# Destination scores spread over the partitions by DMA through DRAM, in a two-layer graph-attention kernel

**Trace summary.** One profiled execution on the slowest core, in us unless ns is written; L12 is line 12 of the kernel. 1 busy time (PEld: TensorE's weight loads), 2 busy tenths in 40 slices (PEclk: granted clock), 3 DMA queues, 4 the chain that ended last, 5 costly groups with the idle time before them and its releaser, 6 DMA issues.

```text
span 1022.1 us, 17098 instructions
## 1 busy us (share of the span) xinstructions
PE 949.8 (93%) x6016; PEld 807.7 (79%) x6016; DVE 747.7 (73%) x2016; ACT 790.8 (77%) x1633; POOL 436.3 (43%) x318
## 2 busy tenths in 40 slices
PE   1568989999999999999999999999999999999984
PEld 1345978889788888978798887978888897989873
DVE  4648676777869687786968778696877778495843
ACT  0358797879789787978978797896979789687862
POOL 1015263361807346280725527171543718172801
PEclk9779999999999999999999999999999999999997
DMA  6011010102010020201002020100202000000001
GB/s 216 0 63 63 8 55 1 63 1 84 1 63 21 1 83 2 83 1 63 21 1 84 1 83 1 69 16 7 78 1 83 2 21 1 2 21 21 2 21 41
DMA packets 28036, 37.01 MB, mean 36 GB/s; under 512 B 937, under 2 KB 19376, under 8 KB 27952
## 3 DMA queue, kind: packets, MB, share of 16 engines
q1 hardware_dynamic: 27952, 35.93, 10.4%
HBM read 27.53 MB, written 8.39 MB: 35 GB/s over the span
## 4 chain that ended last, share of the span: by engine, by line
PE 68%; ACT 16%; DVE 7%; issue 5%; POOL 3%; SPq 1%; DMA 1%; POOLq 0%; ACTq 0%; DVEq 0%
PE bank L325 13%; PE bank L349 11%; PE bank L360 10%; PE bank L288 8%; PE bank L245 7%; PE bank L208 7%; ACT logit L667 6%; PE bank L259 5%; ACT logit L687 4%; POOL logit L518 3%; PE bank L337 3%; ACT logit L684 1%; PE bank L270 1%; DVE mask L816 1%; DVE logit L916 1%
## 5 line engine op out<-in xcount | busy, mean ns | idle before, releaser
L518 POOL TENSOR_TENSOR logit<-logit,mask 128x1024 f32<-128x1024 f32 x160 | 340.4, 2142 | 86.9 <-ACT logit L667 86.9
L325 PEld LDWEIGHTS bank<-xl,logit 128*128 128x128 f32 x2048 | 245.5, 192 | 7.0 <-ACT logit L687 1.3
L325 PE MATMUL bank<-xl,logit 128*128 128x129 f32 x2048 | 249.1, 275 | 1.1 <-ACT logit L687 1.1
L904 DVE CUSTOM_DVE_ANT_0 junk<-bank,mask_T 128x512 bf16<-128x512 f32 x320 | 201.2, 684 | 37.2 <-PE bank L208 36.7
L667 ACT ACTIVATE logit<-bank,xl 128x512 f32<-128x512 f32 x320 | 201.2, 697 | 11.4 <-PE bank L208 11.4
L916 DVE TENSOR_TENSOR logit<-logit,bank 128x1024 f32<-128x1024 f32 x160 | 192.2, 1211 | 19.0 <-PE bank L208 19.0
L532 POOL TENSOR_TENSOR rstd<-var_eps,minus_half 128x4 f32<-128x4 f32 x16 | 16.3, 1017 | 353.9 <-DVE var_eps L877 353.9
L245 PE MATMUL bank<-attn,xs 128*128 128x512 f32 x256 | 121.9, 622 | 23.8 <-ACT xs L623 23.8
L288 PE MATMUL bank<-w_t,x1T 128*128 128x258 f32 (+1 forms) x512 | 133.9, 384 | 0.0
L696 ACT ACTIVATE hid<-bank,rden 128x128 f32<-128x128 f32 x256 | 75.2, 382 | 67.6 <-DVE rden L924 67.6
L360 PE MATMUL bank<-xl,logit 128*128 128x257 f32 x512 | 123.6, 386 | 4.1 <-ACT logit L687 4.1
(11 more groups left out here) (91 smaller groups left out, 1337.2 us busy)
## 6 DMA issues: line engine op xcount, KB each, us to landing
adj_t<-in_adj_dram SPq DMA_DIRECT2D x16, 1024.0 KB, 6.4
x_t<-in_x_dram SPq DMA_DIRECT2D x16, 512.0 KB, 3.9
out_dram<-out_t SPq DMA_DIRECT2D x16, 512.0 KB, 2.9
w_t<-in_L_gnn_W_dram SPq DMA_DIRECT2D x3, 256.0 KB, 7.0
w_t<-in_L_gnn_W_dram SPq DMA_DIRECT2D x1, 512.0 KB, 6.2
hid_T<-in_L_gnn_a_dram SPq DMA_DIRECT2D x1, 256.0 KB, 7.0
hid_T<-in_L_gnn_att_src_dram SPq DMA_DIRECT2D x1, 256.0 KB, 7.5
hid_T<-in_L_gnn_att_dst_dram SPq DMA_DIRECT2D x1, 256.0 KB, 6.8
```

The source lines that it names most:

```text
L325: last = nc.tensor.matmul(u.bank[:, j * D1:(j + 1) * D1], logit[n][:, k, q * P:(q + 1) * P], xl1[g % 2][:, k, n * D1:(n + 1) * D1], start= ...
L518: nc.gpsimd.tensor_tensor(logit[n][:, b, :], logit[n][:, b, :], mask[g % 4][:, b, :], ALU.add).then_inc(masked_ready[layer], 1)
L904: last = nc.vector.tensor_tensor_reduce(junk[:, b, :], u.bank[:], mask_T[g % 4][:, b, :], 1.0, LOWEST, ALU.add, ALU.max, top[:, n, b:b + 1])
```

**Timings so far.**

| | us |
|---|---|
| time, median of 3 runs | 1022.47 (1022.26 to 1023.96) |
| the profiled execution's own time | 1023.87 |
| its span | 1022.1 |
| TensorE matmul busy | 949.8 (93%) |
| TensorE weight load busy (overlaps) | 807.7 (79%) |
| ScalarE busy | 790.8 (77%) |
| VectorE busy | 747.7 (73%) |
| GpSimd busy | 436.3 (43%) |
| chain of work that ended last | PE 68%, ACT 16%, DVE 7%, issue 5%, POOL 3% |

**Task.**

```python
def gat_layer(x, mask, W, a_src, a_dst, bias, concat):   # layer 1: H=4 heads of 128; layer 2: one head of 256
    B, N, _ = x.shape                                     # B=16 graphs, N=512 nodes, 256 features
    H, F = a_src.shape
    xl = (x @ W).reshape(B, N, H, F)
    asrc = jnp.einsum('bnhf,hf->bnh', xl, a_src)
    adst = jnp.einsum('bnhf,hf->bnh', xl, a_dst)
    e = jax.nn.leaky_relu(asrc[:, :, None, :] + adst[:, None, :, :], 0.2)
    e = jnp.where(mask[..., None], e, NEG_INF)
    attn = jax.nn.softmax(e, axis=1)
    out = jnp.einsum('bsdh,bshf->bdhf', attn, xl)
    ...
x = _layernorm(x + _L0_gnn_ref(x, W0, a0, adj))           # layer 0: one attention head, same idea
h = jax.nn.elu(gat_layer(x, mask, W1, att_src1, att_dst1, b1, concat=True))
x = _layernorm(x + gat_layer(h, mask, W2, att_src2, att_dst2, b2, concat=False))
```

**Patch.** The `b_row` transposes are taken out. Instead the sync engine writes the score columns of a graph to a scratch in DRAM (one transfer for each head), waits for them, and reads them back with one transfer as rows on all 128 partitions of the tile `b_rows`; the last layer has its own such pair. `leaky` reads `b_rows` in place of a bank, and GpSimd waits for each half of `leaky` by a semaphore. `junk`, to which VectorE's maxima write what nobody reads, has 8-bit elements in place of 16-bit ones. The order lists of all engines are new: among other things `leaky` and `shifts` of head 0 come one step later (t-3), `normed` and `mix0` stand under t-2, `normed2` under t-6, and three empty steps are added for the sync engine's list.

```diff
-    STEPS = G + 5
+    STEPS = G + 8
...
-        junk = sb("junk", [P, NB, N], BF16)
+        junk = sb("junk", [P, NB, N], mybir.dt.uint8)
...
+        b_rows = sb("b_rows", [P, H + 1, N])
+        b_dram = nc.dram_tensor("b_dram", (2, H + 1, N), F32, kind="Internal").ap()
...
+        def half(g, n, h):
+            return nth(2, g, h) if n == LAST else nth(2 * H, g, 2 * n + h)
...
-            def b_row(g, n):
-                if not live(g):
-                    return
-                if n == 0:
-                    ring.emptied(pe, "xl1", g, NB - 1, 1)
-                if n == LAST:
-                    ring.emptied(pe, "xl2", g, NB - 1)
-                spread(take("b_row", g, n), [b_col(g, n, b) for b in range(NB)])
...
-                b_row(t - 3, 1)
...
-                b_row(t - 3, 2)
...
-                b_row(t - 3, 3)
-                b_row(t - 4, LAST)
...
-                b_row(t - 2, 0)
...
+            def spread_b(g):
+                if not live(g):
+                    return
+                ring.emptied(sp, "xl1", g, NB - 1, 1)
+                for n in range(H):
+                    sp.dma_start(b_dram[g % 2, n, :].rearrange("(q p) -> p q", p=P),
+                                 xl1[g % 2][:, :, AB + H + n],
+                                 allow_slow_non_contiguous=True).then_inc(b_out[0], 16)
+                sp.wait_ge(b_out[0], nth(16 * H, g, 16 * H - 1))
+                if g >= 1:
+                    sp.wait_ge(leaky_ready[0], half(g - 1, H - 1, 1))
+                sp.dma_start(b_rows[:, 0:H, :], b_dram[g % 2:g % 2 + 1, 0:H, :]
+                             .broadcast_to([P, H, N])).then_inc(b_in[0], 16)
+
+            def spread_b2(g):
+                if not live(g):
+                    return
+                ring.emptied(sp, "xl2", g, NB - 1)
+                sp.dma_start(b_dram[g % 2, LAST, :].rearrange("(q p) -> p q", p=P), xl2[:, :, 1],
+                             allow_slow_non_contiguous=True).then_inc(b_out[1], 16)
+                sp.wait_ge(b_out[1], nth(16, g, 15))
+                if g >= 1:
+                    sp.wait_ge(leaky_ready[1], half(g - 1, LAST, 1))
+                sp.dma_start(b_rows[:, LAST, :], b_dram[g % 2, LAST:LAST + 1, :].broadcast_to([P, N])).then_inc(b_in[1], 16)
...
-            load_x(1)
             bias_rows()
-            load_adj(1)
-            for t in range(2, G + 6):
-                load_x(t)
-                load_adj(t)
-                store(t - 6)
+            for t in range(STEPS):
+                step(t)
...
-                if h == 0:
-                    pool.wait_ge(leaky_ready[layer], whole(g, n))
-                else:
-                    ring.emptied(pool, "b_row", g, n)
+                pool.wait_ge(leaky_ready[layer], half(g, n, h))
...
             def leaky(g, n, h):
                 if not live(g):
                     return
-                u = ring.full_for(act, "b_row", g, n)
+                if n in (0, LAST) and h == 0:
+                    act.wait_ge(b_in[of_head(n)], nth(16, g, 15))
                 for b in (2 * h, 2 * h + 1):
-                    last = nc.scalar.activation(logit[n][:, b, :], u.bank[:], ACT.Prelu, bias=a_col(g, n, b),
+                    last = nc.scalar.activation(logit[n][:, b, :], b_rows[:, n, :], ACT.Prelu, bias=a_col(g, n, b),
                                                 alpha=SLOPE)
-                last.then_inc(leaky_ready[of_head(n)] if h == 0 else u.free, 1)
+                last.then_inc(leaky_ready[of_head(n)], 1)
```

More of the change, by code:

```diff
@@ L170, in build @@
         rden_ready = sem("rden_ready")
+        b_out = [sem(f"b_out{i}") for i in (1, 2)]
+        b_in = [sem(f"b_in{i}") for i in (1, 2)]
         e_hid_ready, elu_ready = sem("e_hid_ready"), sem("elu_ready")
@@ L364, in step @@
             def step(t):
-                wa0_rows(t)
-                product2(t - 5, 3)
-                b_row(t - 3, 1)
-                xl2_block(t - 4, 0)
-                gather0(t - 1, 0)
-                c_row(t - 3, 0)
-                xl2_block(t - 4, 1)
-                b_row(t - 3, 2)
[L373 to L378, removed]
@@ L379, in step @@
-                b_row(t - 3, 3)
-                b_row(t - 4, LAST)
-                a_row(t - 4, LAST)
-                gather0(t - 1, 1)
[L383 to L389, removed]
+                hid_rows(t - 4, 3)
+                product2(t - 5, 3)
+                xl2_block(t - 4, 0)
@@ new lines, in step @@
+                a_row(t - 3, 2)
+                xl2_block(t - 4, 1)
+                x1_rows(t - 2, 0)
+                c_row(t - 3, 1)
+                x1_rows(t - 2, 1)
+                xl2_block(t - 4, 2)
+                xl1_half(t - 2, 0, 0)
+                xl2_block(t - 4, 3)
+                xl1_half(t - 2, 0, 1)
+                a_row(t - 3, 3)
+                xl1_half(t - 2, 1, 0)
+                head(t - 3, 0, 0)
+                xl1_half(t - 2, 1, 1)
+                a_row(t - 4, LAST)
@@ new lines, in step @@
+                wa0_rows(t)
+                xl1_half(t - 2, 2, 0)
+                head(t - 3, 0, 1)
+                c_row(t - 3, 2)
+                xl1_half(t - 2, 2, 1)
+                head(t - 3, 1, 0)
+                xl1_half(t - 2, 3, 0)
+                c_row(t - 3, 3)
+                head(t - 3, 1, 1)
+                xl1_half(t - 2, 3, 1)
+                gather0(t - 1, 0)
+                c_row(t - 4, LAST)
+                head(t - 3, 2, 0)
+                a_row(t - 2, 0)
+                head(t - 3, 2, 1)
@@ L390, in step @@
+                gather0(t - 1, 1)
                 mask_rows(t, 0)
-                c_row(t - 3, 3)
+                head(t - 3, 3, 0)
+                mask_rows(t, 1)
                 s_row(t)
-                head(t - 3, 1, 1)
-                mask_rows(t, 1)
-                xl1_half(t - 2, 1, 1)
+                a_row(t - 2, 1)
+                head(t - 3, 3, 1)
                 hidden0(t - 1, 0)
-                head(t - 3, 2, 0)
-                xl1_half(t - 2, 2, 0)
-                c_row(t - 4, LAST)
+                product2(t - 4, 0)
@@ L400, in step @@
+                hid_rows(t - 3, 0)
                 hidden0(t - 1, 1)
[L401 to L409, removed]
+                hid_rows(t - 3, 1)
                 product2(t - 4, 1)
-                hid_rows(t - 3, 1)
+                c_row(t - 2, 0)
@@ L412, in step @@
+                hid_rows(t - 3, 2)
                 product2(t - 4, 2)
-                hid_rows(t - 3, 2)
-                a_row(t - 2, 1)
-                b_row(t - 2, 0)
-                hid_rows(t - 3, 3)
-                a_row(t - 2, 2)
             for t in range(STEPS):
@@ L423, in _, with load_x @@
         def _(sp):
-            def load_x(g):
-                if not live(g):
+            def load_x(g, first=False):
+                if not live(g) or (g == 0 and not first):
                     return
@@ L429, in load_x, with load_adj @@
                 sp.dma_start(x_t[g % 2][:], x[g].rearrange("(b p) n -> p b n", p=P)).then_inc(x_in, 16)
-            def load_adj(g):
-                if not live(g):
+            def load_adj(g, first=False):
+                if not live(g) or (g == 0 and not first):
                     return
@@ L466, in bias_rows, with step @@
                 sp.dma_start(bias3[2:3, :], bias_part2).then_inc(bias3_in, 16)
-            load_adj(0)
-            load_x(0)
+            def step(t):
+                load_adj(t - 2)
+                spread_b(t - 5)
+                load_x(t - 2)
+                store(t - 8)
+                spread_b2(t - 6)
+            load_adj(0, True)
+            load_x(0, True)
             weights()
-            load_x(1)
             bias_rows()
-            load_adj(1)
-            for t in range(2, G + 6):
-                load_x(t)
-                load_adj(t)
-                store(t - 6)
+            for t in range(STEPS):
+                step(t)
             sp.wait_ge(out_stored, 16 * G)
@@ L540, in step @@
             def step(t):
+                masked(t - 4, 3, 0)
+                masked(t - 4, 3, 1)
+                joints(t - 5, LAST)
+                masked(t - 5, LAST, 0)
+                masked(t - 5, LAST, 1)
+                rstd_2(t - 6)
+                joints(t - 3, 0)
+                joints(t - 3, 1)
+                masked(t - 3, 0, 0)
+                rstd_1(t - 2)
+                masked(t - 3, 0, 1)
+                masked(t - 3, 1, 0)
+                masked(t - 3, 1, 1)
+                joints(t - 3, 2)
+                self_mask_T(t - 1)
                 masked(t - 3, 2, 0)
+                joints(t - 3, 3)
                 masked(t - 3, 2, 1)
[L543 to L559, removed]
+                self_mask(t - 2)
             const(nc.gpsimd.memset(ident[:], 0.0))
@@ L731, in step @@
             def step(t):
-                gathered0(t - 1)
[L733 to L758, removed]
-                mask_T_low(t)
@@ L760, in step @@
[L760 to L778, removed]
```

(114 more changed lines are left out.)

**Outcome.** Change in run time: +4.2%.

The changed kernel takes 1065.91 us (median of 4, 1064.4 to 1070.37) against 1023.22 us: 1.0418 times the time before, 95% interval 1.0396 to 1.0439. The forecast was 994 us.

The account below looks back on a forecast made before the run. TensorE was taken to bound the steady part: 1022.5 - 35 (transposes removed) + 7 (fill and drain latency, net) = 994.5 us. Most likely 994 us, with 982 to 1020 holding it 8 times in 10.

Parts of the forecast that it names:

- TensorE bounds the steady part and 2.2 us per graph come out of it, 35 us in all: Steady part: TensorE busy 99.15 of 100 us; removing five broadcasts per graph, 0.44 us each, saves 35 us, nearly all on path.
- the 15 that I took: ScalarE's leaky activations: Prelu from SBUF 712 ns against 697 from a bank, 320 x 15 ns = 5 us, with room.
- the maximum that writes the 8-bit tile: VectorE: the 8-bit junk tile should leave its time alone.
- The four heads' trip takes some 15 us and is just hidden under 18 to 20 us of ScalarE work: Steady part: rows arrive some 15 us on, within 18 to 20 us of ScalarE work from last projection copy to first leaky.
- I had assumed 6 to 10: Heads' trip: scattered DRAM write of 2,048 single floats assumed at 6 to 10 us, no row pricing it.
- Fill and drain grow by 20 us, of which new orders and freer banks give back more than half; 7 us remain: Fill and drain: latency grows about 15 us for the first trip, 5 us for the small one; 7 us left after give-back.
- I had put 5 us for a small trip: Fill and drain: the small trip adds 5 us of exposed latency.
- The strongest way to the other side: Slow writes make leaky 4 us late in 16 steps, delaying TensorE: 994.5 + 64 = 1058 us; slower overall had chance 0.13.

**Why the prediction was wrong.**

The main cause of the slower kernel is waiting for the rows on their way through DRAM: with both trips taken out and the orders left, the changed kernel takes 1002.16 us in place of 1065.91. Of the 62.9 us between the two profiled spans, 7.3 lie before graph 3's mask, 26.2 in the twelve steps after it and 29.4 behind graph 15's.

**TensorE bounds the steady part and 2.2 us per graph come out of it, 35 us in all.** The mechanism was right: without the trips the step fell from 58.95 to 56.6 us and TensorE was busy 99.40 of 100 us. But only 24.1 us of the 35 were gained in the twelve steady steps, and fill and tail kept nothing of the rest: without trips the span was 22.4 us shorter than before. The new activation cost 21 ns more each (718 for 697 ns), near the 15 that I took, and the maximum that writes the 8-bit tile took 685 ns for 684.

**The four heads' trip takes some 15 us and is just hidden under 18 to 20 us of ScalarE work.** This step failed, on the side of the trip. The stretch above it was 18.6 us in the changed kernel, as estimated. The trip, from the last projection copy to the rows, took 19.5 to 23.0 us in the settled steps, 20.8 on average: 1.9 us until the adjacency load ahead of it had got its mask and was issued, 12.4 to 15.2 us from the first of the four writes to the fetch (I had assumed 6 to 10, with no row to go by), 4.3 to 5.9 us for the fetch. So ScalarE waited 0.8 to 4.4 us, 2.2 on average, in each of them, and that ate the 2.3 us that the transposes gave back. With the trip put ahead of the load in the sync engine's list, and nothing else changed, these waits vanished, the kernel took 1035.06 us and its step fell to 56.9 us.

**What I didn't look at: the list of the sync engine.** It issues its transfers in the order of its list, waits included. I followed the trip from its data to its reader and not through the queue that issues it. There the 1 MB adjacency load stands ahead: it costs 1.9 us until it is issued, and then about as much again in the writes, which took 13.6 us behind it and 11.7 us ahead of it. The last layer's own trip weighs on the steps too: taken out alone, it made the twelve steps 14.3 us shorter, as ScalarE then came to the heads' rows 20.2 us after the last copy and not 18.6. Why it comes later is open.

**Fill and drain grow by 20 us, of which new orders and freer banks give back more than half; 7 us remain.** This step failed as well: it was 38.4 us (22.6 and 15.8), and alone it would have put the time out of the range of 982 to 1020 us. With the heads' trip nearly hidden the kernel still took 1035.06 us. The trips add 7.3 us in the fill and 29.4 in the tail, 36.7 in all for the 20 assumed, and nothing was given back: without any trip fill and tail together are still 1.7 us longer than before. The chain of waits of the changed kernel has the last trip of the last graph bare:

```profile
1021.50 0.38 ACT xl L737
1021.88 0.02 issue
1021.90 8.53 DMA b_dram<-xl
1030.43 0.02 issue
1030.44 5.12 DMA b_rows<-b_dram
1035.56 0.02 issue
1035.59 1.34 ACT logit L686 x2
```

13.7 us between a copy and its reader where the four transposes before took 0.66 us in the chain. I had put 5 us for a small trip, as if its size counted; 2 KB of single floats took 8.5 us to write. TensorE's granted clock was lower there too: 0.86 and 0.80 of its 2.4 GHz in the last 112 us, in stretches of 50 and 62 us (a mix of its two levels, 2.4 and 1.2 GHz), in which it was busy 36.5 and 32.2 us; without trips it was 1.00 and 0.86 over the same stretches before the end, with 49.7 and 40.0 us busy. What that cost was not measured by itself.

**Where the sum went wrong.** It forecast 28 us less; the span grew by 40.5. Of the 68.5 us between, 26.2 are the waits in the twelve steps and 31.4 the fill and tail (38.4 for 7). The last 10.9 are the part of the 35 us that was counted on outside the twelve steps; the 38.4 already contain whatever came of it.

**The strongest way to the other side** was named rightly: scattered writes longer than assumed, ScalarE late in every step and TensorE behind it. It put the wait at 4 us in each of 16 steps, where it was 2.2 us, and nothing into the tail, where the trips took 29.4 us. That its 1058 us come near the measured 1065.91 is luck: most of the loss against before lies in fill and tail.

What stays open: how good the new orders would be with the transposes in place. The one attempt at that took 1163.77 us, since the rows held banks that TensorE wanted, and answers a question about the ring of banks, not about the orders.

**What to carry to other kernels.**

A trip through DRAM is priced from the moment its data is ready to the moment its reader may start, and every wait that stands ahead of it in the issuing engine's list belongs to it; here one swap of two lines was worth 31 us. What a transfer saves an engine per step is worth nothing if the trip is longer than the work above it by as much. In the fill and the drain there is less and less work above it, and a small trip is nearly as dear as a large one: the last one of 512 floats took 13.7 us, those of 2,048 floats 16.7 to 18.8 us in the tail. A layout that makes a transfer quicker has to be priced at its reader too: here the write fell from 13.6 to 5.9 us, and each read grew from 718 to 1237 ns.

**What the runs showed of the hardware.**

- Writing scattered floats to DRAM, from the issue of the first write to the issue of the fetch that waits for it: 512 pieces of 4 bytes took 8.3 to 11.0 us in the changed kernel; 2,048 pieces in four transfers 10.8 to 14.1 us with no adjacency load ahead and 12.4 to 15.2 us behind one; 512 pieces of 16 bytes 5.3 to 6.7 us behind a load and only 2.5 to 3.0 us for the last three graphs, when the loads were over (512 pieces of 4 bytes in the same stretch of the same run: 8.0 to 8.4 us). So the number of pieces doesn't explain the time: as many pieces, four times as large, took a third of it. Why was not tested.
- ScalarE read 512 floats at a stride of four in 1237 ns, without a stride in 718 ns.
- VectorE's mask operation took 3.14 us in the kernel before (but 1.21 us at 19.39 us, ahead of every mask addition) and 1.23 us after, with the same shape. In the steady part before, it began while GpSimd was in two mask additions; GpSimd's timeline, then VectorE's:

```profile
395.57 4.22 POOL L518 TENSOR_TENSOR logit<-logit,mask 128x1024 f32<-128x1024 f32 x2 [0.53 <-ACT logit L667]
```

```profile
397.73 3.14 DVE L816 TENSOR_SCALAR mask<-adj_t 128x2048 bf16<-128x2048 int32 x1 [2.28 <-POOL logit L518]
```

It ended at 400.87, 1.08 us after GpSimd was done at 399.79, as if it had stood still until then. The Trainium skill, "SBUF — State Buffer", section "SBUF: two separate sides", says that GpSimd shares a port pair with those VectorE operations that need it, and that whichever of the two starts first holds it for the whole instruction while the other is blocked; this trace agrees. VectorE was busy 79.3 of 100 us before and 80.8 after (600 to 700 us); what the 1.9 us are worth in the time was not tested.
